# DLRM tower on one core: the first layer's products moved between the dot products, and a second macro that reads its eleventh table on chip

### What is the reference?

```python
def reference(dense_ctx, ids, tbl_0, ..., tbl_26, W_top1, b_top1, W_top2, b_top2, W_top3):
    e = jnp.stack([tbl_0[ids[:, 0]], ..., tbl_26[ids[:, 26]]], axis=1)   # (2048, 27, 128), float32
    dot = jnp.einsum('bnd,bmd->bnm', e, e)                               # (2048, 27, 27)
    z = dot.reshape(2048, 27 * 27)[:, pairs]                             # 351 pairs i < j
    h = jnp.concatenate([z, dense_ctx], axis=1)                          # (2048, 367)
    h = jnp.maximum(h @ W_top1 + b_top1, 0.0)                            # 512
    h = jnp.maximum(h @ W_top2 + b_top2, 0.0)                            # 256
    return h @ W_top3
```

### What was edited?

In the orders of the middle macros and of the second macro, `H 2` and `H 3` move from the first tile to the second, the `R` steps stand closer together, and `S` moves behind the last `D`. The last macro keeps the earlier first tile under a new name, and its `G 1` moves ahead by two steps. The fifth macro (index 4) joins `MIXED`.

```diff
--- before.py
+++ after.py
@@ -8,7 +8,7 @@
 SLOTS = ON_POOL + ON_PE
 
 ON_CHIP = ON_PE + [ON_POOL[-1]]
-MIXED = (1,)
+MIXED = (1, 4)
 
 
 def dlrm_tower(nc, dense_t, ids_p, ids_t, tables, w_top1, w_top2, b_top2, w_top3, out):
@@ -89,18 +89,20 @@
     UNITS_ROWS = ["U", "R", "U", "R", "U", "R", "U", "R", "U", "R", "U", "U", ("Z",), "U", "U", ("Y",), "R", "U"]
 
 
-    FIRST_TILE = [("H", 0), ("D", 0, 0, 0), ("H", 1), ("D", 0, 0, 1), ("R", 1, 1), ("D", 0, 1, 0), ("H", 2), ("D", 0, 1, 1), ("R", 1, 2), ("H", 3),
-                  ("R", 1, 3)]
-    SECOND_TILE = [("G", 0), ("D", 1, 0, 0), ("C",), ("G", 1), ("D", 1, 0, 1), ("D", 1, 1, 0), ("S",), ("D", 1, 1, 1)]
+
+
+    FIRST_TILE = [("H", 0), ("D", 0, 0, 0), ("H", 1), ("D", 0, 0, 1), ("R", 1, 1), ("D", 0, 1, 0), ("R", 1, 2), ("D", 0, 1, 1), ("R", 1, 3)]
+    SECOND_TILE = [("H", 2), ("D", 1, 0, 0), ("H", 3), ("D", 1, 0, 1), ("G", 0), ("C",), ("D", 1, 1, 0), ("G", 1), ("D", 1, 1, 1), ("S",)]
 
 
     UNITS_ROWS_0 = [x for x in UNITS_ROWS if x not in (("Z",), ("Y",))] + [("Z",), ("Y",)]
     HOLD = [("U", 1, NO - 2), ("U", 1, NO - 1)]
-    FIRST_TILE_1 = [("D", 0, 0, 0), ("D", 0, 0, 1), ("R", 1, 1), ("D", 0, 1, 0), ("D", 0, 1, 1), ("R", 1, 2), ("H", 0), ("H", 1), ("H", 2), ("H", 3),
-                    ("R", 1, 3)]
-    SECOND_TILE_1 = [("G", 0), ("D", 1, 0, 0), ("C",), ("G", 1), ("D", 1, 0, 1), ("C",), ("D", 1, 1, 0), ("S",), ("D", 1, 1, 1), ("C",)]
-
-    SECOND_TILE_LAST = [("G", 0), ("D", 1, 0, 0), ("D", 1, 0, 1), ("D", 1, 1, 0), ("D", 1, 1, 1), ("G", 1)]
+    FIRST_TILE_1 = [("D", 0, 0, 0), ("D", 0, 0, 1), ("R", 1, 1), ("D", 0, 1, 0), ("H", 0), ("D", 0, 1, 1), ("R", 1, 2), ("H", 1), ("R", 1, 3)]
+    SECOND_TILE_1 = [("H", 2), ("D", 1, 0, 0), ("H", 3), ("D", 1, 0, 1), ("G", 0), ("C",), ("D", 1, 1, 0), ("G", 1), ("C",), ("D", 1, 1, 1), ("S",), ("C",)]
+
+    FIRST_TILE_LAST = [("H", 0), ("D", 0, 0, 0), ("H", 1), ("D", 0, 0, 1), ("R", 1, 1), ("D", 0, 1, 0), ("H", 2), ("D", 0, 1, 1), ("R", 1, 2), ("H", 3),
+                       ("R", 1, 3)]
+    SECOND_TILE_LAST = [("G", 0), ("D", 1, 0, 0), ("D", 1, 0, 1), ("G", 1), ("D", 1, 1, 0), ("D", 1, 1, 1)]
 
     def steps_of(order, m):
 
@@ -129,7 +131,7 @@
     STEPS = steps_of(PRO, -1)
     STEPS += steps_of(FIRST_D, 0)
     for mm in range(NM - 1):
-        STEPS += steps_of(UNITS_ROWS if mm else UNITS_ROWS_0, mm) + steps_of(FIRST_TILE if mm else FIRST_TILE_1, mm + 1)
+        STEPS += steps_of(UNITS_ROWS if mm else UNITS_ROWS_0, mm) + steps_of(FIRST_TILE_LAST if mm == NM - 2 else FIRST_TILE if mm else FIRST_TILE_1, mm + 1)
         STEPS += steps_of(SECOND_TILE_LAST if mm == NM - 2 else SECOND_TILE if mm else SECOND_TILE_1, mm + 1)
     STEPS += [("T", n) for n in range((NF + 3) // 4)] + [("P", c) for c in range(len(ZC))] + [("S", NM - 2)]
     STEPS += steps_of([x for x in FIRST_TILE + SECOND_TILE if x[0] in "HGS"], NM)
```

### Where does the old version spend its time?

How to read it: one execution, slowest core, us unless ns; L and a number is a source line. 1 busy time by engine, 2 the same in 40 slices (tenths; PEclk the granted TensorE clock), 3 DMA queues, 4 the chain that set the end, 5 groups by cost and what they waited for, 6 DMA issues and landing times.

```text
span 374.3 us, 14398 instructions
## 1 busy us (share of the span) xinstructions
PE 327.6 (88%) x6249; PEld 307.0 (82%) x6249; DVE 261.7 (70%) x769; ACT 189.9 (51%) x270; POOL 262.4 (70%) x277
## 2 busy tenths in 40 slices
PE   0767697998889977899899998999899998999787
PEld 0766696897779966799789997899789987998776
DVE  5488899889289972499539973799269954991141
ACT  2254661476427534375356544555447544654453
POOL 5777778777777777777777777777777777777000
PEclk9988599999999998999999999999999999999999
DMA  6988679466436564366526662546536652631000
GB/s 164 216 224 207 160 157 236 117 214 111 102 84 215 106 118 99 103 195 108 127 74 208 110 126 81 198 113 115 110 91 205 115 124 58 206 83 53 18 4 0
DMA packets 35779, 48.22 MB, mean 129 GB/s; under 512 B 16961, under 2 KB 27862, under 8 KB 35717
## 3 DMA queue, kind: packets, MB, share of 16 engines
q1 hardware_dynamic: 26533, 29.59, 26.7%
q0 software_dynamic: 8640, 17.71, 24.3%
q10 hardware_dynamic: 544, 0.00, 0.1%
HBM read 38.10 MB, written 9.18 MB: 126 GB/s over the span
## 4 chain that ended last, share of the span: by engine, by line
PE 72%; DMA 10%; issue 7%; POOL 4%; DVE 3%; ACT 2%; SPq 1%; ACTq 0%
PE turned L438 19%; PE turned L440 18%; PE dot_ps L465 12%; PE turned L450 6%; DMA work<-in_tbl_dram 6%; PE h_ps L494 6%; PE h_ps L495 4%; PE h_ps L496 4%; POOL emb L419 4%; DMA before_weights<-in_tbl_dram 4%; PE h_ps L540 2%; DVE onehot L681 2%; DMA emb<-in_tbl_dram,ids_sb 1%; PE turned L480 1%; ACT emb_t L583 1%
## 5 line engine op out<-in xcount | busy, mean ns | idle before, releaser
L419 POOL DMA_INDIRECT emb<-in_tbl_dram,ids_sb x270 | 261.7, 969 | 83.7 <-issue 79.9
L681 DVE TENSOR_SCALAR onehot<-idsb,rowid 125x256 fp32r<-125x256 int32 x666 | 206.3, 384 | 15.8 <-PE turned L440 12.1
L438 PE MATMUL turned<-onehot,tab_hi 125*128 125x256 f32 x666 | 173.1, 297 | 12.9 <-DVE tab_lo L659 12.3
L440 PE MATMUL turned<-onehot,tab_lo 125*128 125x256 f32 x666 | 167.5, 289 | 0.0
L438 PEld LDWEIGHTS turned<-onehot,tab_hi 125*128 125x128 f32 x666 | 131.6, 198 | 14.1 <-issue 13.5
L440 PEld LDWEIGHTS turned<-onehot,tab_lo 125*128 125x128 f32 x666 | 131.8, 198 | 0.0
L583 ACT COPY emb_t<-turned 128x512 f32<-128x512 f32 x64 | 80.4, 1266 | 8.9 <-PE turned L450 8.9
L575 ACT COPY emb_t<-turned 128x256 f32<-128x256 f32 x76 | 52.6, 694 | 54.9 <-PE turned L440 54.9
L465 PE MATMUL dot_ps<-emb_t 128*27 128x27 f32 x4096 | 53.7, 193 | 16.6 <-issue 14.7
L465 PEld LDWEIGHTS dot_ps<-emb_t 128*27 128x27 f32 x4096 | 44.8, 104 | 27.1 <-issue 18.1
L721 DVE SCALAR_TENSOR_TENSOR h_lo<-h_ps,h_hi 128x256 fp32r<-128x256 f32 x32 | 13.5, 422 | 57.0 <-ACT h_hi L623 54.4
(11 more groups left out here) (53 smaller groups left out, 191.0 us busy)
## 6 DMA issues: line engine op xcount, KB each, us to landing
idsb<-in_ids_t_dram SPq DMA_DIRECT2D x81, 125.0 KB
gram<-work SPq DMA_DIRECT2D x7, 864.0 KB
emb<-in_tbl_dram,ids_sb POOLq DMA_INDIRECT x270
gram<-work SPq DMA_DIRECT2D x7, 416.0 KB
work<-in_tbl_dram SPq DMA_DIRECT2D x6, 448.0 KB
work<-gram SPq DMA_DIRECT2D x77, 27.0 KB
before_weights<-in_tbl_dram SPq DMA_DIRECT2D x3, 448.0 KB
before_layers<-in_W_top_dram SPq DMA_DIRECT2D x3, 256.0 KB, 9.1
```

What stands on the lines that cost most here:

```text
L419: nc.gpsimd.indirect_dma_start(out=emb[:, tile, n, :], out_offset=None, in_=tables[f], in_offset=bass.IndirectOffsetOnAxis(ap=ids_sb[:, T ...
L438: nc.tensor.matmul(bank[:, 0:MACRO], tab_hi[0:RP, CHUNK0[n] + k, :], onehot[0:RP, c % RING, :], start=(k == 0), stop=False)
L440: nc.tensor.matmul(bank[:, 0:MACRO], tab_lo[0:RP, CHUNK0[n] + k, :], onehot[0:RP, c % RING, :], start=False, stop=(k == KTS[n] - 1)).then_ ...
L681: nc.vector.tensor_scalar(onehot[0:RP, c % RING, :], idsb[0:RP, u % NIDS, :], rowid[KTS[n]][0:RP, k:k + 1], None, ALU.is_equal).then_inc(o ...
```

### How fast was the old version?

| what | before |
|---|---|
| time, median of 3 | 377.52 us (376.86 to 509.3) |
| the profiled execution | 376.09 us |
| its span | 374.3 us |
| TensorE busy | 327.6 us, 88% |
| VectorE busy | 261.7 us, 70% |
| ScalarE busy | 189.9 us, 51% |
| GpSimd busy | 262.4 us, 70% |

### What happened to the run time?

Slower: a run takes 1.7% more time than it did.

| what | before | after |
|---|---|---|
| time, median of 6 | 381.52 us (376.86 to 509.3) | 385.36 us (382.21 to 386.4) |
| ratio | | 1.0171, interval 1.0137 to 1.0204 |
| the profiled execution | 376.09 us | 384.82 us |
| its span | 374.3 us | 383.0 us |

The kernel became slower, by 1.7%: 6.5 us of 381.5. Disturbed executions are left out of every ratio, so a ratio is not the quotient of the two medians. Taken again with four executions beside 25 of the kernel before, the ratio was 1.0141 (1.0078 to 1.0205), or 5.3 us of 378.39.

A forecast was written before the change was run, and what follows sets the result against it. TensorE was taken to bound the kernel from the second macro on. The terms +2.2 us (table), -1.0 us (middle macros) and -1.0 us (second macro) summed to +0.2 us: 377.7 us, range 374.5 to 381.0.

The forecast's parts named there:

- 2.2 us of it: Fifth macro's eleventh table: ten chunks add 2.4 us to TensorE, two transposes fall away, net +2.2 us on the path.
- TensorE bounds: From the second macro on, TensorE bounds, with 72% of the span in the chain of waits; VectorE holds 3%.
- a pass costs 0.12 us: Fifth macro's one-hot chunks: each costs TensorE two passes of 0.12 us, not the 290 ns of a pipelined record.
- two gathers fewer give next to nothing: GpSimd drops two gathers, 2.5 us; its last landing moves ahead, giving back only the little TensorE waits there.
- VectorE has room for ten comparisons: Ten more comparisons on VectorE, which was idle behind a full ring for 2.6 us in that stretch.
- the new order gains 1.0 us in the middle macros and 1.0 us in the second: Dot-product issue gaps shrink 0.2 us in each of five middle macros; second macro's H 0 waits less, 1.0 us.
- the other side: D 1,0,0 has 0.3 us less TensorE work ahead while the last transposed rows are copied, 1.05 us each.

The follow-up runs named there:

- the whole change with the low part moved: Kernel after, with VectorE's low part of the pairs one unit earlier before the fifth macro's dot products; ratio 1.0073 (1.0015 to 1.0131).
- the whole change once more: The kernel after, unchanged, measured again against the kernel before; ratio 1.0141 (1.0078 to 1.0205).

### Why was the prediction wrong?

**The main cause of the measured outcome** is the eleventh table of the fifth macro, made on chip: alone it made the kernel slower by a ratio of 1.0097 (1.0054 to 1.0141), 3.7 us, and 3.2 us of that lie in the macro's one-hot stretch, which grew from 23.32 to 26.51 us. That stretch took 26.51 to 26.58 us in all three traces with the table and without a further edit, and 23.32 to 23.54 us in the three without it. The forecast had 2.2 us of it. The new order alone has a ratio of 1.0060 (1.0024 to 1.0097), 2.3 us; where in the kernel that is lost stays open in part. Forecast was no change, 377.7 us in a range of 374.5 to 381.0 us; measured were 385.36 us and a ratio of 1.0171. The sum forecast +0.2 us over the kernel before and the ratio is worth 6.5 us: both parts cost more than their terms.

**Right: TensorE bounds, and a pass costs 0.12 us.** Ten chunks of two passes were put at 2.4 us, less 0.2 us of transposes. With TensorE's wait for VectorE taken away the stretch grew by just this, 2.2 us. Records of 0.28 us that start every 0.12 us have to be counted by their starts. The Trainium skill, page "Perfetto Trace Analysis", section "Summary: the profiler window per engine type", says that for TensorE the reported end is an estimate; the trace agrees, as each record overlaps the next two.

**Right: two gathers fewer give next to nothing.** GpSimd left the chain of waits, and the last macro's one-hot stretch fell by 0.45 us (23.76 to 23.31 us), as much as in the kernel with the new order alone, which drops none.

**Wrong: VectorE has room for ten comparisons.** The prediction took 2.6 us of idle time behind a full ring, in 200 to 250 us, as room in that stretch, and charged nothing. That idle time belongs to the sixth macro and ends as its one-hot stretch begins; the fifth has 2.0 us in the same place. Behind it, in the kernel before too, VectorE compares without a pause, 66 comparisons in 20.39 us up to the low part of the pairs, which stands behind them in its order. With ten more, 0.31 us each, it came late, and H 0, the first block of the first layer, waited for it: 1.03 us between the last one-hot matmul and H 0. With that one operation moved ahead of the last comparisons the stretch fell from 26.52 to 25.51 us. The time did not resolve this 1.0 us.

**Wrong: the new order gains 1.0 us in the middle macros and 1.0 us in the second.** This is the step that failed most: -2.0 us forecast, +2.3 us measured with the order alone (0.9 to 3.7 us in its interval). Issue gaps in 88 to 320 us did shrink, from 12.9 us to 8.6 and 9.9 us in two traces of the whole change and 9.2 us with the order alone; but they were 10.5 us with the old order and the table alone, so part of the fall is scatter. The prediction also named the other side, less TensorE work ahead of D 1,0,0 (the first dot products of the second tile) while the last rows are copied, but put it at 0.3 us (G 0 against H 2) and left it out of the sum. The work that counts starts one step sooner. From the transposes of R 1,2 to D 1,0,0 of the sixth macro TensorE took 4.0 us before, some 0.3 us of it idle, and 4.0 us after, 1.0 us of it waiting, so its work there fell from 3.7 to 3.0 us. With R 1,2 and R 1,3 closer together, and H 3 and G 0 no longer between them and D 1,0,0, TensorE had 1.1 us of work (H 2) to cover copies of 0.93 and 1.0 to 1.25 us that ScalarE takes one after the other. Five times D 1,0,0 waited, 2.5 us with the order alone. With H 3 put back ahead of D 1,0,0 these waits went, and the ratio was 1.0015 in place of 1.0060, with intervals that overlap. In the second macro the gain of 1.0 us did not show: its dot-product stretch took 20.22 us against 19.83 us, with 3.4 us at half the clock in the first and none in the second; in the one trace of the new order without such a fall it took 19.72 us. The chain through ScalarE stayed and ended in a dot product instead of a first-layer step.

**Open.** The order alone lost 2.3 us, and its new waits are 2.5 us while 3.7 us of issue gaps went (12.9 to 9.2 us). So these two do not add up to the loss. Up to 1.7 us of the traced difference is the clock, at half for 3.4 us more; the executions that were timed do not differ so (mean granted clock 0.97 with the order alone and before). Rows tell of short losses that the list of waits does not have: from the start of four transposes to the start of the next step it is 0.59 us where dot products follow, and 0.36 to 0.41 us where a hidden layer's step does. The new order has two such places with dot products in a macro, the old one had one, which makes some 1.2 us in six macros (an estimate). The one-hot stretches of the order alone, too, were 1.3 us longer in sum, 0.9 us of it in the third macro; the kernel with the table alone, in the old order, had 0.6 us of that as well, and the whole change with the low part moved had 0.2 us. No run separated these.

### What carries over to other kernels?

Before work is added to an engine that has idle time, look where the idle time lies and what stands behind the new work in that engine's order: ten comparisons of 0.31 us cost 1 us over TensorE's own work because an operation that others wait for stood behind them in the queue. Before a step is taken away from between a copy and its reader, sum the copies that the other engine still has to do ahead of that one: here two copies of about 1 us each stood against 1.1 us of other work, and the reader waited up to 1.0 us; with 2.2 us of other work it did not wait. Where two small effects of unlike sign are changed at once, time each alone; here each alone was a loss.

### What did the runs show of the hardware?

The same work at the start of the kernel took from 90.31 to 95.28 us in seven traces, 5 us of scatter in a span of 377 us. One cause is TensorE's granted clock. It fell to 0.50, that is 1.2 GHz, in different places in every trace; the kernel after, the whole change once more, and the kernel with the table alone (40 slices of 9.6 us):

```profile
PEclk9999698999899989999999999999999999999999
```

```profile
PEclk9987699989699999999999999999999999999989
```

```profile
PEclk9989699999899999999999999999999999999879
```

The table alone shows it in its last slices, 6.8 us from 360.1 us on, and there its rest of the span took 60.51 us against 56.98 us. In the whole change once more TensorE waited 4.0 us at once for a gather, up to 79.6 us and ahead of the second macro's first one-hot matmul, which was in neither the trace of before nor the first trace of after; the clock fell to half at 79.1 us, at the end of that wait, and again at 99.6 us. A difference of two single traces at this size has to be split at the first changed step, what stands ahead of it left out, and the time at half the clock counted in what is left.
